# Embedding lookups by matmul: two parts in the 32-bit rounded type instead of three in bf16, for eight tables instead of six

### What is the reference?

```python
e = jnp.stack([tbl_0[ids[:, 0]], ..., tbl_25[ids[:, 25]]], axis=1)         # 512 x 26 x 128
combined = jnp.concatenate([dense[:, None, :], e], axis=1)                 # 512 x 27 x 128
interactions = jnp.einsum('bfd,bgd->bfg', combined, combined)
iu, ju = jnp.triu_indices(27, k=1)
z = jnp.concatenate([dense, interactions[:, iu, ju]], axis=1)
h = jnp.concatenate([z, dense], axis=1)                                    # 512 x 607
h = jnp.maximum(h @ W_top1 + b_top1, 0.0)                                  # 607 x 512
h = jnp.maximum(h @ W_top2 + b_top2, 0.0)                                  # 512 x 256
y = h @ W_top3                                                             # 256 x 1
```

### Which lines change?

The value is split into two parts of type float32r (the first rounded by ScalarE, the second the rest, by one subtraction on VectorE) instead of three in bf16, and the one-hots are float32r too. VectorE compares the int32 ids themselves; the conversion to f16 on ScalarE is gone. Eight tables are looked up, so 18 are left to be gathered, 72 gathers in all. The parts have two buffers instead of three. The groups of gathered tables are formed anew: four of four tables and one of two.

```diff
--- before.py
+++ after.py
@@ -31,8 +31,7 @@
 from concourse import mybir
 
 F32 = mybir.dt.float32
-BF16 = mybir.dt.bfloat16
-F16 = mybir.dt.float16
+F32R = mybir.dt.float32r
 I32 = mybir.dt.int32
 U32 = mybir.dt.uint32
 ALU = mybir.AluOpType
@@ -43,12 +42,13 @@
 QUADS = P // Q
 SLOTS = 32
 GROUP = 4
-RESIDENT = 6
-PARTS = 3
+RESIDENT = 8
+PARTS = 2
 BANKS = 2
 WARM = 8
 BANK = 512
 TABLES = 3
+SPLITS = 2
 CHUNKS = 7
 
 
@@ -87,10 +87,9 @@
         pairs = sb("pairs", [P, 2, CHUNKS, P])
         identity = sb("identity", [P, P])
         table = sb("table", [VP, TABLES, VC, D])
-        parts = sb("parts", [VP, TABLES, PARTS, VC, D], BF16)
-        onehot = sb("onehot", [VP, 2, VC, TILES * P], BF16)
+        parts = sb("parts", [VP, SPLITS, PARTS, VC, D], F32R)
+        onehot = sb("onehot", [VP, 2, VC, TILES * P], F32R)
         ids_wide = sb("ids_wide", [P, 2, TILES * P], I32)
-        ids16 = sb("ids16", [P, 2, TILES * P], F16)
         row_index = sb("row_index", [VP, VC], I32)
         row_number = sb("row_number", [VP, VC])
         w1d = sb("w1d", [P, 2, N1])
@@ -123,11 +122,8 @@
         row_index_ready = sem("row_index_ready")
         row_number_ready = sem("row_number_ready")
         wide_landed = [sem(f"wide_landed{j}") for j in range(RESIDENT)]
-        ids16_ready = sem("ids16_ready")
         onehot_ready = sem("onehot_ready")
         high_ready = sem("high_ready")
-        residue_ready = sem("residue_ready")
-        middle_ready = sem("middle_ready")
         low_ready = sem("low_ready")
         found = sem("found")
         found_copied = sem("found_copied")
@@ -182,7 +178,7 @@
             sp.dma_start(ids_sb[:], ids.rearrange("(p t) f -> p t f", t=TILES)).then_inc(ids_landed, 16)
             for j in range(RESIDENT):
                 if j >= 2:
-                    sp.wait_ge(ids16_ready, j - 1)
+                    sp.wait_ge(onehot_ready, VC * (j - 1))
                 sp.dma_start(ids_wide[:, j % 2], small_ids[j:j + 1, :].to_broadcast([P, TILES * P])).then_inc(wide_landed[j], 16)
                 if j >= TABLES:
                     sp.wait_ge(low_ready, 2 * (j - TABLES + 1))
@@ -241,13 +237,13 @@
 
                 if j >= 2:
                     pe.wait_ge(found_copied, j - 1)
-                for part, ready in enumerate((high_ready, middle_ready, low_ready)):
+                for part, ready in enumerate((high_ready, low_ready)):
                     for c in range(VC):
                         if c in (0, VC // 2):
                             pe.wait_ge(ready, 2 * j + 1 + (c > 0))
                         if part == 0:
                             pe.wait_ge(onehot_ready, VC * j + c + 1)
-                        last = pe.matmul(found_ps[j % 2], parts[:, j % TABLES, part, c, :], onehot[:, j % 2, c, :],
+                        last = pe.matmul(found_ps[j % 2], parts[:, j % SPLITS, part, c, :], onehot[:, j % 2, c, :],
                                          start=(part == 0 and c == 0), stop=(part == PARTS - 1 and c == VC - 1))
                 last.then_inc(found, 1)
 
@@ -391,25 +387,13 @@
                 act.wait_ge(h2_done[0], t + 1)
                 act.activation(h2[:, 0, :], h2_ps[0], ACT.Relu, bias=b2[:, 0:1]).then_inc(h2_relued[0], 1)
 
-            def convert_ids(j):
-                act.wait_ge(wide_landed[j], 16)
-                if j >= 2:
-                    act.wait_ge(onehot_ready, VC * (j - 1))
-                act.copy(ids16[:, j % 2, :], ids_wide[:, j % 2, :]).then_inc(ids16_ready, 1)
-
             def high(j):
 
-                if j >= TABLES:
-                    act.wait_ge(found, j - TABLES + 1)
+                if j >= SPLITS:
+                    act.wait_ge(found, j - SPLITS + 1)
                 for h, cs in enumerate(HALVES):
                     act.wait_ge(table_landed[j][h], 32)
-                    act.copy(parts[:, j % TABLES, 0, cs], table[:, j % TABLES, cs]).then_inc(high_ready, 1)
-
-            def middle(j):
-
-                for h, cs in enumerate(HALVES):
-                    act.wait_ge(residue_ready, 2 * j + h + 1)
-                    act.copy(parts[:, j % TABLES, 1, cs], table[:, j % TABLES, cs]).then_inc(middle_ready, 1)
+                    act.copy(parts[:, j % SPLITS, 0, cs], table[:, j % TABLES, cs]).then_inc(high_ready, 1)
 
             def copy_found(j):
 
@@ -426,10 +410,7 @@
                 if k == 4:
                     relu_h1(s)
 
-            convert_ids(0)
             high(0)
-            middle(0)
-            convert_ids(1)
             high(1)
             for j in range(RESIDENT):
                 if j > 0:
@@ -440,10 +421,7 @@
                     if bank(0, k) == 0:
                         copy_group(act, act.copy, 0, k)
                 if j + 2 < RESIDENT:
-                    convert_ids(j + 2)
                     high(j + 2)
-                if j + 1 < RESIDENT:
-                    middle(j + 1)
             copy_found(RESIDENT - 1)
             for k in BEFORE_STAGES:
                 if bank(1, k) == 0:
@@ -476,24 +454,18 @@
 
             def one_hot(j, cs):
 
-                dve.wait_ge(ids16_ready, j + 1)
+                dve.wait_ge(wide_landed[j], 16)
                 if j >= 2:
                     dve.wait_ge(found, j - 1)
                 for c in range(cs.start, cs.stop):
-                    dve.tensor_scalar(onehot[:, j % 2, c, :], ids16[0:VP, j % 2, :], row_number[:, c:c + 1],
+                    dve.tensor_scalar(onehot[:, j % 2, c, :], ids_wide[0:VP, j % 2, :], row_number[:, c:c + 1],
                                       None, ALU.is_equal).then_inc(onehot_ready, 1)
 
-            def residue(j, h):
+            def low(j, h):
 
                 dve.wait_ge(high_ready, 2 * j + h + 1)
-                half = table[:, j % TABLES, HALVES[h]]
-                dve.tensor_tensor(half, half, parts[:, j % TABLES, 0, HALVES[h]], ALU.subtract).then_inc(residue_ready, 1)
-
-            def low(j, h):
-
-                dve.wait_ge(middle_ready, 2 * j + h + 1)
-                dve.tensor_tensor(parts[:, j % TABLES, 2, HALVES[h]], table[:, j % TABLES, HALVES[h]],
-                                  parts[:, j % TABLES, 1, HALVES[h]], ALU.subtract).then_inc(low_ready, 1)
+                dve.tensor_tensor(parts[:, j % SPLITS, 1, HALVES[h]], table[:, j % TABLES, HALVES[h]],
+                                  parts[:, j % SPLITS, 0, HALVES[h]], ALU.subtract).then_inc(low_ready, 1)
 
             def stage(s, k):
                 if k == 0:
@@ -512,18 +484,14 @@
             dve.tensor_copy(row_number[:], row_index[:]).then_inc(row_number_ready, 1)
             dve.wait_ge(row_number_ready, 1)
             one_hot(0, HALVES[0])
-            residue(0, 0)
+            low(0, 0)
             one_hot(0, HALVES[1])
-            residue(0, 1)
-            low(0, 0)
             low(0, 1)
             for j in range(RESIDENT):
                 for k in beside_lookup(j):
                     if bank(0, k) == 1:
                         copy_group(dve, dve.tensor_copy, 0, k)
                 if j + 1 < RESIDENT:
-                    residue(j + 1, 0)
-                    residue(j + 1, 1)
                     one_hot(j + 1, slice(0, VC))
                     low(j + 1, 0)
                     low(j + 1, 1)
```

### What does the profiler show before the change?

How to read it: one execution, slowest core, us unless ns; L and a number is a source line. 1 busy time by engine, 2 the same in 40 slices (tenths; PEclk the granted TensorE clock), 3 DMA queues, 4 the chain that set the end, 5 groups by cost and what they waited for, 6 DMA issues and landing times.

```text
span 130.7 us, 2841 instructions
## 1 busy us (share of the span) xinstructions
PE 109.6 (84%) x1092; PEld 84.4 (65%) x1092; DVE 75.1 (57%) x232; ACT 63.5 (49%) x188; POOL 79.2 (61%) x87
## 2 busy tenths in 40 slices
PE   5679999999999968999878993864899539689993
PEld 5523535545464758898776992754888539587991
DVE  3198689999998399204799311399610310994012
ACT  3156599796260699314795031199204003990101
POOL 3778777787878787777877877778777720000000
PEclk9976999999999999999999999999999995999999
DMA  2899999699932121221212212212122110000000
GB/s 71 244 261 285 258 253 264 184 261 356 391 115 54 40 65 40 65 59 41 65 43 58 65 40 60 53 55 60 40 60 60 45 40 0 3 5 0 0 0 6
DMA packets 6152, 13.29 MB, mean 102 GB/s; under 512 B 2077, under 2 KB 2077, under 8 KB 6010
## 3 DMA queue, kind: packets, MB, share of 16 engines
q1 hardware_dynamic: 3578, 7.85, 20.2%
q0 software_dynamic: 2560, 5.25, 15.0%
HBM read 13.09 MB, written 0.00 MB: 100 GB/s over the span
## 4 chain that ended last, share of the span: by engine, by line
POOL 59%; issue 19%; PE 14%; DMA 3%; DVE 3%; POOLq 1%
POOL rows L218 59%; PE layer_ps L275 6%; PE layer_ps L299 4%; DVE pairs L377 3%; PE gram L269 2%; DMA rows<-table,ids_sb 2%; DMA ids_sb<-ids 1%; PE layer_ps L308 1%; POOLq L73 1%; PE turned L237 1%; DVE y L474 0%
## 5 line engine op out<-in xcount | busy, mean ns | idle before, releaser
L218 POOL DMA_INDIRECT rows<-table,ids_sb x80 | 78.4, 980 | 25.4 <-issue 24.1
L250 PE MATMUL gram<-onehot,parts 125*128 125x512 bf16 x144 | 34.1, 393 | 2.2 <-ACT parts L406 2.0
L377 DVE COPY pairs<-gram 32x56 f32<-32x56 f32 x128 | 27.7, 216 | 11.2 <-PE gram L269 8.9
L377 ACT COPY pairs<-gram 32x56 f32<-32x56 f32 x128 | 24.9, 195 | 5.4 <-PE gram L269 3.4
L250 PEld LDWEIGHTS gram<-onehot,parts 125*128 125x128 bf16 x144 | 14.3, 100 | 19.9 <-ACT parts L406 2.8
L275 PE MATMUL layer_ps<-pairs,w1p 128*128 128x128 f32 x224 | 26.9, 277 | 0.2 <-issue 0.2
L275 PEld LDWEIGHTS layer_ps<-pairs,w1p 128*128 128x128 f32 x224 | 25.7, 192 | 1.0 <-issue 1.0
L269 PE MATMUL gram<-cols 128*64 128x56 f32 x512 | 18.2, 229 | 5.5 <-DVE pairs L377 4.8
L269 PEld LDWEIGHTS gram<-cols 128*64 128x64 f32 x512 | 16.9, 143 | 7.3 <-ACT pairs L377 5.5
L366 DVE COPY cols<-turned 128x512 f32<-128x512 f32 x10 | 10.5, 1047 | 19.3 <-PE turned L237 19.2
L237 PE MATMUL turned<-identity,rows 128*128 128x128 f32 x80 | 12.1, 277 | 9.2 <-DMA rows<-table,ids_sb 9.2
(11 more groups left out here) (27 smaller groups left out, 47.3 us busy)
## 6 DMA issues: line engine op xcount, KB each, us to landing
table<-table SPq DMA_DIRECT2D x12, 224.0 KB
w1p<-w_pairs SPq DMA_DIRECT2D x1, 1792.0 KB, 10.3
ids_wide<-small_ids SPq DMA_DIRECT2D x6, 256.0 KB, 5.7
rows<-table,ids_sb POOLq DMA_INDIRECT x80, 2.6
w1d<-w_dense SPq DMA_DIRECT2D x1, 512.0 KB, 5.5
w2s<-w SPq DMA_DIRECT2D x1, 512.0 KB, 11.3
table<-table SPq DMA_DIRECT2D x12, 26.0 KB
dense_sb<-dense SPq DMA_DIRECT2D x1, 256.0 KB, 6.1
```

The lines of the kernel that those rows point to most:

```text
L218: pool.indirect_dma_start(rows[:, t, n, :], None, tables[n], bass.IndirectOffsetOnAxis(ap=ids_sb[:, t, f - 1:f].bitcast(U32), axis=0)).the ...
L250: last = pe.matmul(found_ps[j % 2], parts[:, j % TABLES, part, c, :], onehot[:, j % 2, c, :], start=(part == 0 and c == 0), stop=(part == ...
L377: last = copy(pairs[Q * j:Q * (j + 1), t % 2, :, Q * quad + u * UQ:Q * quad + (u + 1) * UQ], unit[Q * quad:Q * (quad + 1), :, g:g + CHUNKS ...
```

### What were the times without the change?

| | |
|---|---|
| time, median of 3 runs | 131.61 us (130.87 to 132.28) |
| profiled execution, span | 130.7 us |
| busy: PE / DVE / ACT / POOL | 109.6 / 75.1 / 63.5 / 79.2 us |
| gathers on POOL (L218) | 80, busy 78.4 us, idle before them 25.4 us, of that "issue" 24.1 us |
| lookup products on PE (L250) | 144 |
| one-hots on DVE (L483) | 48 |
| subtractions on DVE (L490, L495) | 12 and 12 |
| chain that ended last | POOL rows L218 59% of the span, issue 19%, PE 14% |

### Did it help?

Run time went up by 2.5%.

The changed kernel took 135.89 us (median, 134.1 to 150.23), against 131.79 us before in the same comparison: a ratio of 1.0252, 95% interval 1.0189 to 1.0315. In a second comparison it took 137.36 us (136.72 to 137.87) against 132.04 us: 1.0394, interval 1.0301 to 1.0486. It is slower by 2 to 5%, where 126 us was forecast.

What follows compares the result with a forecast made beforehand. The later of two bounds was to set the end: gathers, 120.5 us, or lookups, with the first stage starting near 49 us and 77 us following, 49 + 77 = 126 us; range 121 to 139 us.

Steps and rivals of the forecast that it cites:

- the lookups would let the first stage start at 49 us: VectorE sets the pace of eight table lookups at 4.9 us a table; the first stage starts near 49 us.
- 77 us without a wait for gathered rows: From first stage to end, before the change: 130.7 - 44.6 - 9.2 = 77 us, with TensorE's gather waits taken out.
- eight gathers fewer at an unchanged 1.28 us each: GpSimd's gathers, 72 instead of 80 at 1.28 us each: last lands near 96.7 us, end by that bound 120.5 us.
- 0.45 was assumed: VectorE's time for one 32-bit one-hot, estimated at 0.45 us, between 0.31 and 0.64 us.
- the feared slowness of the rounded type: TensorE's lookup products at half the bf16 pace, 0.44 us each: 7.1 us a table, 145 us in all.
- 5.5 + 39 + 2 = 46.5 us of the forecast: VectorE's lookup work: start at 5.5 us, eight tables at 4.9 us for 39 us, two group copies 2 us.
- The strongest slower case that was named: In the lookups: rounded products at half the bf16 pace, 145 us; one-hots at 0.64 us instead, 138 us; slower overall 0.28.

### Why was the prediction wrong?

The forecast was 126 us: eight gathers fewer would bring the last landing to 96.7 us, the lookups would let the first stage start at 49 us, and 77 us without a wait for gathered rows would follow. The lookups, not the gathers, were to set the end.

**The step that failed: eight gathers fewer at an unchanged 1.28 us each.** The price of a gather was taken from the kernel before (78.4 us busy and 24.1 us of issue over 80) and held fixed, while the change altered what VectorE does beside the gathers. After it, the 72 gathers were busy for 87.4 us, with 21.6 us of issue between them, so one cost (87.4 + 21.6) / 72 = 1.51 us. The longer gathers took 72 x (1.214 - 0.980) = 16.8 us more and outweighed the 8 x 1.28 = 10.2 us that eight gathers are worth: the last landing went from 106.9 to 113.6 us, 6.7 us later instead of 10 us earlier. So the gathers still set the end, and TensorE waited 12.6 us for gathered rows. The work after the last landing took 22.1 instead of 23.8 us, and the span went from 130.7 to 135.7 us.

**The main cause of the slower kernel is that VectorE's one-hots, now written in 32 bits from SBUF to SBUF, hold up GpSimd's gathers.** The 14 gathers beside the one-hots took 2.28 us on average, the other 58 took 0.96 us; five of the 14 end 0.1 us after a run of eight one-hots does, and the longest took 4.86 us. With 48 of the 64 one-hots left out the gathers averaged 0.994 us and the kernel took 123.21 us. With the ids read from PSUM, VectorE busy without a break and the one-hots still written in 32 bits, they averaged 1.008 us (that kernel took 140.54 us, since its slower one-hots, 0.67 us each, made the lookups late). With 16-bit ids and a 32-bit output they stayed at 1.193 us. With the new number format alone, on six tables, they averaged 1.099 us and the kernel was 7% slower; with eight tables alone, in the old format, they stayed at 0.976 us. Whether it is the reading from SBUF or the faster pace that tells the one-hots apart from those out of PSUM stays open.

The Trainium skill's page "SBUF — State Buffer", section "Who interferes with whom", says that when VectorE runs in a mode that uses two ports, whichever of VectorE and GpSimd issues first holds the ports that they share for the whole instruction, and the other is blocked meanwhile. It counts `tensor_scalar`, which makes the one-hots here, among the operations that can enter such a mode. The 32-bit one-hots agree with this in part: the gathers beside them took 2.28 us on average, but three that lay wholly inside a run took 1.10 to 1.28 us, and others were held over a run of eight instructions and not over one. The 16-bit one-hots of before are `tensor_scalar` from SBUF to SBUF as well, so by this section they could block too; here they hardly do (0.980 us, the longest gather 1.36 us), and the measurement decides. In which mode VectorE ran, and why some gathers are held over a whole run, no run here shows.

**The lookups were forecast well in themselves.** A 32-bit one-hot took 3.25 / 8 = 0.41 us (0.45 was assumed) and a product in the rounded type 3.9 / 16 = 0.24 us in the kernel with 48 one-hots left out, against 0.222 in bf16. So the feared slowness of the rounded type did not come. VectorE was through with its last table at 42.5 us, earlier than the 5.5 + 39 + 2 = 46.5 us of the forecast. That the first stage still started at 57.3 us and not at 49 was again the gathers: TensorE stood for 7.2 and 3.7 us, ahead of the last lookup and behind it, before transposes whose rows had not landed. Without these two waits the start would be near 57.3 - 7.2 - 3.7 = 46.4 us, an estimate.

**The 77 us from the first stage to the end held.** Where TensorE waited for gathered rows for 0.3 us or not at all, it was 120.0 - 44.0 = 76.0 us with the one-hots left out, and 138.7 - 62.7 = 76.0 us with the ids from PSUM.

**The strongest slower case that was named was the wrong one.** It had the products at half the pace, or one-hots that take longer themselves. The measured slowness has its place on GpSimd, whose gathers the change did not touch, except in number.

### What carries over to other kernels?

When a chain of gathers by GpSimd sets the end, price a change on VectorE also by what it does to a gather beside it: one that writes wider elements can make each gather longer, as here, and a term "n fewer at the old price" hides that. Look in the timeline for gathers that end just as a run of VectorE instructions does. A cheap test keeps VectorE busy in another form (here from PSUM) and reads the mean length of the gathers.

### What did the runs show of the hardware?

- Beside one-hots of 125 x 512 written in 32 bits from SBUF (0.41 us each, eight in a row) gathers took up to 4.86 us and 2.28 us on average; with one-hots in 16 bits (0.31 us each) the longest gather was 1.36 us.
- In the rounded 32-bit type 16 products of 512 columns took 3.9 us together, 0.24 us each, close to bf16 (0.222 us), although their weight loads took 203 ns instead of 100.
- While TensorE waited for gathered rows after the change, its granted clock was 0.66 in the stretch from 40 to 50 us, with TensorE busy 4.05 of 10 us; with 48 of the 64 one-hots left out, and 0.3 us of such waits in all, it was 1.00 throughout.
